# A gated cross-attention kernel: the row maximum's slots over both row halves of the array, and the key and value banks of layer 0 emptied by another engine

## The chip, the cores and the metric

One core of one Trainium2 chip. The metric is the device time of one execution in microseconds, as the median of several runs; lower is better.

## The reference

The input x is 16 x 256 x 128, the context 16 x 1601 x 128, all float32. Four blocks follow each other, each added to x through a gate:

```python
x = x + tanh(g_xattn[0]) * L0_xattn(layernorm(x), ctx, ctx, keep, Wq, bq, Wk, bk, Wv, bv, Wo, bo)
x = x + tanh(g_ffn[0])   * L0_ffn(layernorm(x), W_fc, ln_w, ln_b, W_proj)      # ternary weights
x = x + tanh(g_xattn[1]) * L1_xattn(ctx, ctx, layernorm(x), mask, Wq, Wk, Wv, Wo, bo)
x = x + tanh(g_ffn[1])   * L1_ffn(layernorm(x), router_w, w1, w3, w2)          # 8 experts, top 2
# attention, 16 heads of 8:  softmax(q k^T / sqrt(8) + mask) v, then the output product
```

Layer 0 masks whole keys, layer 1 has a mask for each query and key. The change touches the two attentions alone.

## The kernel before

A batch element has 256 queries (two tiles of 128), 1601 keys (13 tiles: twelve of 128 and one of 65) and 16 heads. Queries and keys are split into three bf16 parts, laid out in `qx` and `kx` so that one product over 52 rows gives the score of a head, with rows for the bias and for the negated row maximum (49 rows without the latter). Head pair p has its head j in rows 64j onward: j = 0 uses the lower 64 rows of TensorE's array, j = 1 the upper 64. These are the two row halves.

The attention runs as a pipeline over batch elements. The body for element b computes the exponentials and the values of b, the row maxima of b+1 (`mx_on`), the key and query projections of b+2 (`prep`), the values' projection of b+1 (`vals`), and the end of b-1 (`epi`). Bodies -2 and -1 only prepare, 0 to 13 do everything (`steady`), 14 has no `prep`, 15 no maxima. Every engine walks the same 52 steps `tau` (4 groups of two head pairs x 13 key tiles), that is 104 units u = 2 tau + j, and they meet through semaphores; each engine works strictly through its own program.

- **TensorE** (`pe_body`), in a step: in layer 1 the mask into both banks; the score unit 2 tau (two matmuls of 256 columns, half 0); the row-maximum slot of unit 2 tau, if it has one; the score unit 2 tau + 1 (half 1); the slot of that unit; the values of step tau - 2 (`values`, four outputs in four column groups, float32); then at most one extra job: a piece of K at steps 1, 2, 7, 8 (`AT_K`), of V at 15, 17, 19, 21 (`AT_V`), transposes or products at 3 to 6, 9, 11, 13, 30, and in layer 1 transposes of the mask at `AT_T`.
- **Score banks**: three (`NSB`). Scores and extra jobs take them in turn (`slot`). TensorE adds to `filled`; ScalarE (`act_body`) empties every one of them, in the same order, and adds to `evac`; TensorE's n-th bank waits until bank n-3 is empty.
- **Row maxima**: 64 slots a body, two buffers `rowmax` of two banks each. A slot (k, j, p, qt, half) is two matmuls of 401 keys for one head (`rowmax_slot`, line 386), both in the row half of that head, and one reduction on VectorE over the two banks: `tensor_reduce` to one value in layer 0 (line 628), a custom add-and-maximum with the mask in layer 1 (line 633). TensorE fills buffer k only when `rm_free` says that slot k-2 is reduced. In both layers the slots lie at units 13m + (0, 1, 3, 4, 6, 8, 9, 11); an even unit has a slot with j = 1, an odd one with j = 0. So 12 of the 52 steps have two slots (tau mod 13 = 0, 4, 8) and 40 have one.
- **VectorE** (`dve_body`) has the reductions, one small reduction of all maxima per half body (lines 618 and 655), the normalisation before the query projection (line 646) and the division of the last element's values (lines 638 and 640). It walks the units u.
- **GpSimd** splits maxima, queries and keys into parts (the keys after `kf_ready`), SyncE issues the DMAs that stage and place them.

The lines of the groups: 355 scores, 367 values, 344/346 mask, 479 K, 486 V, 528 exponential, 582 and 592 the emptying of K (layer 0) and V.

## Time and profile before

| | us |
|---|---|
| median of 3 runs | 3608.06 (3605.73 to 3625.34) |
| the profiled execution | 3593.29 |
| its span | 3591.5 |
| layer 0 attention, body -1 to 15, about | 92 to 1370 |
| layer 1 attention, body -1 to 15, about | 1640 to 3200 |

Busy time is what the hardware profiler recorded for each engine; a matmul's record overlaps its neighbours', so TensorE's share says where it has work in flight, not how fast it streams. The two feed-forward blocks (some 1370 to 1500 us and from 3200 us on) are the same in both kernels.

### The profile page before, as it was taken

How to read it: one execution, taken by the hardware profiler on the slowest of the kernel's cores; microseconds unless marked ns; L12 is line 12 of the kernel's file. 1: busy time of each engine (PE TensorE's matmuls, PEld its weight loads, DVE VectorE, ACT ScalarE, POOL GpSimd, SP SyncE). 2: the span in 40 equal slices, each digit the busy share in tenths (PEclk: the TensorE clock that was granted, in tenths of full speed). 3: DMA queues.
4: the chain of work that ended last, by engine and by line, in shares of the span. 5: the costliest groups of instructions: out<-in, count | busy, mean ns of one | idle time of the engine just before them, and what ended most of it. 6: DMA issues, size and time to landing. Idle time of an engine off the chain costs nothing. (4 is left out here: it accounts for less than half of the span.)

```text
span 3591.5 us, 81516 instructions
## 1 busy us (share of the span) xinstructions
PE 3300.7 (92%) x31648; PEld 1384.4 (39%) x31648; DVE 2351.4 (65%) x4267; ACT 2266.2 (63%) x4420; POOL 753.7 (21%) x675
## 2 busy tenths in 40 slices
PE   0999999999999996569999999999999999969999
PEld 0233333333333333323333333333333333326665
DVE  1788888888888845456666666666666666415555
ACT  0188888888888895415666666766666667742222
POOL 3132212232112202242212222222222121000000
PEclk7599999999999998858999999999999999989999
DMA  5424433344433300173333333444443333010000
GB/s 102 74 57 89 90 79 66 66 82 94 79 75 66 64 8 7 46 117 83 74 79 82 54 77 82 88 88 88 88 86 72 73 76 55 11 37 7 6 6 7
DMA packets 90088, 231.45 MB, mean 64 GB/s; under 512 B 16169, under 2 KB 50393, under 8 KB 83578
## 3 DMA queue, kind: packets, MB, share of 16 engines
q1 hardware_dynamic: 86650, 213.86, 30.2%
q10 hardware_dynamic: 3072, 12.59, 1.5%
q8 instruction: 245, 4.01, 0.5%
q14 instruction: 121, 0.99, 0.1%
HBM read 158.56 MB, written 54.92 MB: 59 GB/s over the span
## 5 line engine op out<-in xcount | busy, mean ns | idle before, releaser
L528 ACT ACTIVATE probs<-a_scores 128x512 f32<-128x512 f32 (+1 forms) x3328 | 1798.9, 597 | 469.6 <-PE a_scores L355 418.0
L633 DVE CUSTOM_DVE_ANT_1 a_masked<-a_rowmax,a_mbias 128x802 bf16<-128x802 f32 x1024 | 995.7, 992 | 574.1 <-PE a_rowmax L386 573.2
L628 DVE TENSOR_REDUCE a_mx<-a_rowmax 128x1 f32<-128x802 f32 x1024 | 986.1, 990 | 255.4 <-PE a_rowmax L386 243.8
L386 PE MATMUL a_rowmax<-kx,qx 49*128 49x401 bf16 x4096 | 1003.5, 348 | 93.2 <-PEq L379 76.4
L367 PE MATMUL a_pv<-probs,vx 128*9 128x256 f32 (+1 forms) x13344 | 1037.6, 383 | 2.5 <-issue 2.0
L355 PE MATMUL a_scores<-qx,kx 52*128 52x256 bf16 (+1 forms) x6656 | 1008.8, 274 | 5.8 <-issue 2.0
L355 PEld LDWEIGHTS a_scores<-qx,kx 52*128 52x128 bf16 (+1 forms) x6656 | 389.5, 96 | 655.9 <-ACT probs L528 286.8
L367 PEld LDWEIGHTS a_pv<-probs,vx 128*9 128x9 f32 (+1 forms) x13344 | 198.1, 88 | 448.6 <-issue 325.6
L386 PEld LDWEIGHTS a_rowmax<-kx,qx 49*128 49x128 bf16 x4096 | 286.1, 95 | 193.8 <-issue 83.5
L344 PE MATMUL a_scores<-a_mbiasT,ident_bf 64*64 64x512 bf16 x1536 | 313.9, 398 | 47.0 <-ACT probs L528 43.2
L664 POOL CAST a_nparts<-a_nm 128x16 bf16<-128x16 f32 x64 | 12.7, 198 | 1561.8 <-POOLq L675 1021.1
L346 PE MATMUL a_scores<-a_mbiasX,ident_bf 64*64 64x512 bf16 x1536 | 313.9, 402 | 0.0
L1265 ACT ACTIVATE f_sg<-f_pg 128x512 f32<-128x512 f32 x128 | 76.3, 597 | 244.8 <-PE f_pg L1224 244.8
L344 PEld LDWEIGHTS a_scores<-a_mbiasT,ident_bf 64*64 64x64 bf16 x1536 | 90.4, 103 | 321.1 <-ACT probs L528 302.7
L720 POOL TENSOR_SCALAR a_mbias<-a_mask_in 128x1601 bf16<-128x1601 int32 x32 | 180.2, 5632 | 2.4
L479 PE MATMUL a_scores<-a_ctxT,a_wk 128*128 128x400 f32 (+1 forms) x256 | 131.4, 601 | 47.5 <-PEq L477 47.5
L1337 DVE TENSOR_TENSOR f_hT<-f_pu,f_sg 128x512 f32<-128x512 f32 x128 | 88.5, 692 | 94.4 <-PE f_pu L1226 90.2
L1224 PE MATMUL f_pg<-f_xnT,f_w 128*128 128x512 f32 x256 | 135.7, 612 | 13.8 <-PEq L1241 11.4
L592 ACT COPY vx<-a_scores 128x512 f32<-128x512 f32 (+1 forms) x128 | 64.7, 506 | 125.3 <-PE a_scores L486 125.3
L486 PE MATMUL a_scores<-a_wv,a_ctxT 128*128 128x128 f32 (+1 forms) x832 | 133.8, 302 | 2.3 <-issue 2.3
L1235 PEld LDWEIGHTS f_po<-f_w,f_hT 128*128 128x128 f32 x1024 | 123.1, 192 | 26.8 <-issue 26.8
L1226 PE MATMUL f_pu<-f_xnT,f_w 128*128 128x512 f32 x256 | 133.0, 601 | 0.0
(139 smaller groups left out, 2270.6 us busy)
## 6 DMA issues: line engine op xcount, KB each, us to landing
key_parts<-a_kparts SPq DMA_DIRECT2D x64, 600.4 KB, 9.0
kx<-key_parts SPq DMA_DIRECT2D x128, 300.2 KB
...
kx<-key_parts SPq DMA_DIRECT2D x128, 200.1 KB
...
kx<-key_parts SPq DMA_DIRECT2D x128, 100.1 KB
qx<-query_parts SPq DMA_DIRECT2D x128, 96.0 KB
...
```

The costliest lines, as they stand in the source:

```text
L344: nc.tensor.matmul(scores[bank_a][rows, :], ident_bf[rows, rows], mbiasT[rows, par, t:t + 1, :].broadcast_to([64, 2, S]), start=True, stop ...
L346: nc.tensor.matmul(scores[bank_b][across, :], ident_bf[rows, rows], mbiasX[rows, par, t:t + 1, :].broadcast_to([64, 2, S]), start=True, st ...
L355: mm = nc.tensor.matmul(scores[bank][0:w, pp * S:(pp + 1) * S], kx[at:at + ROWS, par, p, t * P:t * P + w], qx[at:at + ROWS, par, p, :], st ...
L367: mm = nc.tensor.matmul(pv[at:at + DH + 1, 0:S], vx[0:w, of, t, 2 * (2 * g + pp) + j, :], probs[0:w, (2 * tau + j) % NPB, pp * S:(pp + 1) ...
L386: mm = nc.tensor.matmul(rowmax[k % 2][:, 512 * c:512 * c + RMW], qx[at:at + MAX_ROW, nxt, p, qt * P:(qt + 1) * P], kx[at:at + MAX_ROW, nxt ...
L486: mm = nc.tensor.matmul(scores[bank][0:w, (t - a) * D:(t - a + 1) * D], ctxT[:, nxt, t * P:t * P + w], wv[:, :], start=True, stop=True)
L528: nc.scalar.activation(probs[0:w, u % NPB, :], scores[bank][0:w, :], ACT.Exp, scale=SCALE)\
L628: nc.vector.tensor_reduce(mx[:, qt, j, p, half:half + 1], src, AX.XY, ALU.max)\
L633: nc.vector.tensor_tensor_reduce(masked[:, k % 2], src, over, 1.0, LOWEST, ALU.add, ALU.max, mx[:, qt, j, p, half:half + 1]).then_inc(rm_f ...
L720: ins = nc.gpsimd.tensor_scalar(mbias[:, par, qt, :], mask_in[:, qt, :], 0.0, MASKED, ALU.is_equal, ALU.mult)
L1224: nc.tensor.matmul(pg[k % 2][:, :], w1[:, e, c * P:(c + 1) * P], xnT[:, par, :], start=True, stop=True).then_inc(gates_ready, 1)
L1226: nc.tensor.matmul(pu[k % 2][:, :], w3[:, e, c * P:(c + 1) * P], xnT[:, par, :], start=True, stop=True).then_inc(ups_ready, 1)
```

## The change

1. **Layer 0, `spread_slots`**: the slots stay at the same units, but a slot is now (k, p, qt, quarter): the same 401 keys for both heads of the pair, one matmul in each row half, one bank each. `tensor_reduce` gives two values over the innermost axis, and `mx` holds four quarters. Each matmul adds to `rm_filled`, and VectorE waits for two a slot.
2. **Layer 1, `paired_slots`**: a slot is what it was; the units are 26m + (0, 1, 2, 4, 5, 8, 9, 11, 12, 13, 16, 17, 18, 20, 21, 25). Now 24 steps have two slots, 16 have one, and 12 have none (tau mod 13 = 3, 7, 11).
3. **Layer 0, bodies with exponentials (`by_dve`)**: VectorE empties the K and V banks, at the odd unit of their step behind that unit's reduction: `tensor_scalar` with the bias for K, `tensor_copy` for V. They have semaphores of their own, `filled_dve` and `evac_dve`; ScalarE counts the bank and goes on. VectorE signals `kf_ready` after the last piece of K, with a drain.

```diff
--- before.py
+++ after.py
@@ -53,10 +53,16 @@
 NRM = HP * 2 * QT * 2
 
 
-def rowmax_slots():
+def spread_slots():
+
+    units = [13 * m + o for m in range(8) for o in (0, 1, 3, 4, 6, 8, 9, 11)]
+    return {u: (k, k // 8, k // 4 % 2, k % 4) for k, u in enumerate(units)}
+
+
+def paired_slots():
 
     at, seen = {}, [0, 0]
-    units = [13 * m + o for m in range(8) for o in (0, 1, 3, 4, 6, 8, 9, 11)]
+    units = [26 * m + o for m in range(4) for o in (0, 1, 2, 4, 5, 8, 9, 11, 12, 13, 16, 17, 18, 20, 21, 25)]
     for k, u in enumerate(units):
         j = 1 - u % 2
         i = seen[j]
@@ -65,10 +71,11 @@
     return at
 
 
-ROWMAX = rowmax_slots()
 HALF_K = NRM // 2
 HALF_TAU = TAUS // 2
-assert all((k < HALF_K) == (p < HP // 2) == (u < UNITS // 2) for u, (k, j, p, qt, half) in ROWMAX.items())
+SPREAD, PAIRED = spread_slots(), paired_slots()
+assert all((k < HALF_K) == (p < HP // 2) == (u < UNITS // 2) for u, (k, p, *_) in SPREAD.items())
+assert all((k < HALF_K) == (p < HP // 2) == (u < UNITS // 2) for u, (k, j, p, *_) in PAIRED.items())
 
 
 def width(t):
...
+        slots = SPREAD if first else PAIRED
...
-        mx = sb("mx", [P, QT, 2, HP, 2], F32)
+        mx = sb("mx", [P, QT, 2, HP, 4 if first else 2], F32)
...
+        filled_dve = sem("filled_dve")
+        evac_dve = sem("evac_dve")
...
+        RM_FILLED = 2 if first else 1
...
@@ -320,16 +331,27 @@
 
         def pe_body(par, exp, mx_on, prep, vals, epi, s0):
             nxt = 1 - par
+            by_dve = first and exp
             count = [0]
-
-            def slot():
+            owners = []
+            filled_of = {False: filled, True: filled_dve}
+
+            def wait_evacuated(n):
+
+                if owners[n]:
+                    pe.wait_ge(evac_dve, sum(owners[:n + 1]))
+                else:
+                    pe.wait_ge(evac, NSB + n + 1 - sum(owners[:n + 1]))
+
+            def slot(dve_empties=False):
                 n = count[0]
-                pe.wait_ge(evac, n + 1)
+                if n < NSB:
+                    pe.wait_ge(evac, n + 1)
+                else:
+                    wait_evacuated(n - NSB)
                 count[0] = n + 1
+                owners.append(dve_empties)
                 return (s0 + n) % NSB
-
-            def wait_evacuated(n):
-                pe.wait_ge(evac, n + NSB + 1)
 
             def mask_units(tau, bank_a, bank_b):
                 t = tau % KT
...
@@ -372,8 +394,7 @@
                 mm.then_inc(pv_done, 1)
 
             def rowmax_slot(u):
-                k, j, p, qt, half = ROWMAX[u]
-                at = 64 * j
+                k, *what = slots[u]
                 if k == 0:
                     pe.wait_ge(parts_in[nxt][0], PARTS_IN)
                     pe.sem_inc(parts_in[nxt][0], -PARTS_IN)
@@ -381,12 +402,21 @@
                     pe.wait_ge(parts_in[nxt][1], PARTS_IN)
                     pe.sem_inc(parts_in[nxt][1], -PARTS_IN)
                 pe.wait_ge(rm_free, k + 1)
-                for c in range(2):
-                    o = (2 * half + c) * RMO
+                if first:
+                    p, qt, quarter = what
+                    banks = [(0, quarter), (1, quarter)]
+                else:
+                    j, p, qt, half = what
+                    banks = [(j, 2 * half), (j, 2 * half + 1)]
+                for c, (j, quarter) in enumerate(banks):
+                    rows, o = slice(64 * j, 64 * j + MAX_ROW), quarter * RMO
                     mm = nc.tensor.matmul(rowmax[k % 2][:, 512 * c:512 * c + RMW],
-                                          qx[at:at + MAX_ROW, nxt, p, qt * P:(qt + 1) * P],
-                                          kx[at:at + MAX_ROW, nxt, p, o:o + RMW], start=True, stop=True)
-                mm.then_inc(rm_filled, 1)
+                                          qx[rows, nxt, p, qt * P:(qt + 1) * P],
+                                          kx[rows, nxt, p, o:o + RMW], start=True, stop=True)
+                    if first:
+                        mm.then_inc(rm_filled, 1)
+                if not first:
+                    mm.then_inc(rm_filled, 1)
 
             slot_of = {}
             nmax = 0
...
@@ -475,17 +505,17 @@
                     if i == 0:
                         pe.wait_ge(ctx_in[par], 16)
                         pe.sem_inc(ctx_in[par], -16)
-                    bank = slot()
+                    bank = slot(by_dve)
                     nc.tensor.matmul(scores[bank][:, 0:KW[i]], wk[:, :], ctxT[:, par, KO[i]:KO[i] + KW[i]],
-                                     start=True, stop=True).then_inc(filled, 1)
+                                     start=True, stop=True).then_inc(filled_of[by_dve], 1)
                 if vals and tau in AT_V:
-                    bank = slot()
+                    bank = slot(by_dve)
                     a, b = VT[AT_V.index(tau)]
                     for t in range(a, b):
                         w = width(t)
                         mm = nc.tensor.matmul(scores[bank][0:w, (t - a) * D:(t - a + 1) * D],
                                               ctxT[:, nxt, t * P:t * P + w], wv[:, :], start=True, stop=True)
-                    mm.then_inc(filled, 1)
+                    mm.then_inc(filled_of[by_dve], 1)
                 if vals and not exp and tau == AFTER_V:
                     pe.drain().then_inc(v_done, 1)
                 if vals and not first and tau in AT_T:
...
                                                      mbias[:, nxt, qt, t * P:t * P + w], ident_bf[:, :])
                     mm.then_inc(filled, 1)
             n = count[0]
-            pe.wait_ge(evac, n)
-            pe.sem_inc(evac, -n)
+            taken = sum(owners)
+            assert not any(owners[n - NSB:])
+            pe.wait_ge(evac, n - taken)
+            pe.sem_inc(evac, taken - n)
+            if taken:
+                pe.wait_ge(evac_dve, taken)
+                pe.sem_inc(evac_dve, -taken)
             if exp:
                 pe.wait_ge(pv_free, GROUPS)
                 pe.sem_inc(pv_free, -GROUPS)
...
@@ -513,13 +548,19 @@
 
         def act_body(par, exp, mx_on, prep, vals, epi, s0):
             nxt = 1 - par
+            by_dve = first and exp
             count = [0]
+            left = [0]
 
             def slot():
                 n = count[0]
-                act.wait_ge(filled, n + 1)
+                act.wait_ge(filled, n - left[0] + 1)
                 count[0] = n + 1
                 return (s0 + n) % NSB
+
+            def leave_to_dve():
+                count[0] += 1
+                left[0] += 1
 
...
@@ -575,7 +616,9 @@
                     else:
                         nc.scalar.copy(qf[:, :], scores[bank][:, 0:S]).then_inc(evac, 1)
                     act.drain().then_inc(q_ready, 1)
-                if prep and tau in AT_K:
+                if by_dve and ((prep and tau in AT_K) or (vals and tau in AT_V)):
+                    leave_to_dve()
+                if prep and tau in AT_K and not by_dve:
...
@@ -604,30 +647,50 @@
                         act.dma_start(mbiasX[0:64, nxt], mbiasT[64:128, nxt, 0:KT - 1, :]).then_inc(mbias_crossed, 16)
                         act.dma_start(mbiasX[64:128, nxt], mbiasT[0:64, nxt, 0:KT - 1, :]).then_inc(mbias_crossed, 16)
             n = count[0]
-            if n:
-                act.sem_inc(filled, -n)
+            if n > left[0]:
+                act.sem_inc(filled, left[0] - n)
             if exp:
                 act.sem_inc(pv_done, -TAUS)
             return n
 
+        def slots_before(tau, exp, mx_on, prep, vals, epi):
+
+            n = 2 * min(tau + 1, TAUS) * exp
+            for on, places in ((epi, AT_E), (epi, (AT_A, AT_W)), (exp, (AT_MAX_B,)), (mx_on, (AT_MAX_A,)),
+                               (prep, (AT_XN, AT_Q)), (prep, AT_K), (vals, AT_V)):
+                n += sum(p < tau for p in places) * on
+            return n
+
         def dve_body(par, exp, mx_on, prep, vals, epi, b):
             nxt = 1 - par
+            by_dve = first and exp
+            taken = [0]
+            s0 = sum(slots_before(TAUS, **flags) for _, flags in before)
+            assert not first or slots_before(TAUS, **steady) % NSB == 0
+
+            def bank_at(tau):
+                taken[0] += 1
+                dve.wait_ge(filled_dve, taken[0])
+                return (s0 + slots_before(tau, exp, mx_on, prep, vals, epi)) % NSB
+
             for u in range(UNITS):
                 if mx_on and u == UNITS // 2:
                     dve.drain()
                     nc.vector.tensor_reduce(nm[:, 0], mx[:, :, :, 0:HP // 2, :], AX.X, ALU.max)\
                         .then_inc(mx_a_ready, 1)
-                if mx_on and u in ROWMAX:
-                    k, j, p, qt, half = ROWMAX[u]
+                if mx_on and u in slots:
+                    k, *what = slots[u]
                     if k == 0 and not first:
                         dve.wait_ge(mbias_ready, 1)
                         dve.sem_inc(mbias_ready, -1)
-                    dve.wait_ge(rm_filled, k + 1)
+                    dve.wait_ge(rm_filled, RM_FILLED * (k + 1))
                     src = rowmax[k % 2][:, :].rearrange("q (c k) -> q c k", c=2)[:, :, 0:RMW]
                     if first:
-                        nc.vector.tensor_reduce(mx[:, qt, j, p, half:half + 1], src, AX.XY, ALU.max)\
+                        p, qt, quarter = what
+                        nc.vector.tensor_reduce(mx[:, qt, :, p, quarter], src, AX.X, ALU.max)\
                             .then_inc(rm_free, 1)
                     else:
+                        j, p, qt, half = what
                         m = mbias[:, nxt, qt, 2 * half * RMO:2 * half * RMO + 2 * RMO + 1]
                         over = bass.AP(m.tensor, m.offset, [m.ap[0], (RMO, 2), (1, RMW)])
                         nc.vector.tensor_tensor_reduce(masked[:, k % 2], src, over, 1.0, LOWEST, ALU.add, ALU.max,
@@ -650,11 +713,28 @@
                                                       rstd[:, bass.ds((b + 2) * QT + qt, 1)],
                                                       ALU.subtract, ALU.mult)
                     ins.then_inc(xn_ready, 1)
+                tau = u // 2
+                if by_dve and prep and u % 2 and tau in AT_K:
+                    i = AT_K.index(tau)
+                    bank = bank_at(tau)
+                    nc.vector.tensor_scalar(kf[:, KO[i]:KO[i] + KW[i]], scores[bank][:, 0:KW[i]], bk[:, 0:1], None,
+                                            ALU.add).then_inc(evac_dve, 1)
+                    if i == 3:
+                        dve.drain().then_inc(kf_ready, 1)
+                if by_dve and vals and u % 2 and tau in AT_V:
+                    a, z = VT[AT_V.index(tau)]
+                    w = width(a)
+                    bank = bank_at(tau)
+                    nc.vector.tensor_copy(vx[0:w, nxt, a:z, :, 0:DH],
+                                          scores[bank][0:w, 0:(z - a) * D]
+                                          .rearrange("k (t h e) -> k t h e", h=H, e=DH)).then_inc(evac_dve, 1)
+            if taken[0]:
+                dve.sem_inc(filled_dve, -taken[0])
             if mx_on:
                 dve.drain()
                 nc.vector.tensor_reduce(nm[:, 1], mx[:, :, :, HP // 2:, :], AX.X, ALU.max)\
                     .then_inc(mx_b_ready, 1)
-                dve.sem_inc(rm_filled, -NRM)
+                dve.sem_inc(rm_filled, -RM_FILLED * NRM)
                 if not first:
                     dve.sem_inc(mbias_free, 1)
 

```

## Rows read from the trace of the kernel before

**Rows 1.** The page, part 1: busy us (share of the span) and instructions of each engine.

```profile
PE 3300.7 (92%) x31648; PEld 1384.4 (39%) x31648; DVE 2351.4 (65%) x4267; ACT 2266.2 (63%) x4420; POOL 753.7 (21%) x675
```

**Rows 2.** Busy time by stretch: layer 0 body, layer 1 body, layer 0's body -1.

```profile
core 0: us, PE busy (x) PEld busy (x) DVE busy (x) ACT busy (x) POOL busy (x), PEclk, DMA share, GB/s
700.72:776.73 76.01, 75.77 (x811) 29.04 (x811) 63.11 (x71) 63.56 (x125) 17.80 (x19) 1.00 0.40 78
1828.71:1926.33 97.62, 94.34 (x1022) 37.92 (x1022) 63.30 (x133) 66.95 (x129) 25.85 (x20) 1.00 0.41 81
92.00:163.50 71.50, 63.93 (x169) 17.16 (x169) 59.36 (x65) 6.23 (x12) 15.47 (x13) 0.52 0.51 89
```

**Rows 3.** VectorE's timeline, ends of two bodies of layer 0: start us, length us, line.

```profile
700.72 0.19 DVE L655 TENSOR_REDUCE a_nm<-a_mx 128x16 f32<-128x32 f32 x1
...
776.71 0.19 DVE L655 TENSOR_REDUCE a_nm<-a_mx 128x16 f32<-128x32 f32 x1
```

**Rows 4.** Groups by form, 300 to 1280 us: count, busy us, mean ns, idle before.

```profile
L628 DVE TENSOR_REDUCE a_mx<-a_rowmax 128x1 f32<-128x802 f32 x830 | 800.0, 990 | 160.8 <-PE a_rowmax L386 151.7
L528 ACT ACTIVATE probs<-a_scores 128x512 f32<-128x512 f32 x1244 | 668.6, 598 | 63.4 <-PE a_scores L355 29.9 <-issue 6.3
...
L582 ACT ACTIVATE a_kf<-a_scores,a_bk 128x400 f32<-128x400 f32 x36 | 21.5, 596 | 16.9 <-PE a_scores L479 16.9
```

**Rows 5.** TensorE's timeline in layer 0: two steps with one slot (odd, even).

```profile
701.68 0.40 PE L355 MATMUL a_scores<-qx,kx 52*128 52x256 bf16 x4
...
702.35 0.62 PE L367 MATMUL a_pv<-probs,vx 65*9 65x256 f32 x8
702.90 0.94 PE L479 MATMUL a_scores<-a_ctxT,a_wk 128*128 128x401 f32 x2
703.77 0.28 PE L355 MATMUL a_scores<-qx,kx 52*128 52x256 bf16 x1
703.78 0.34 PE L386 MATMUL a_rowmax<-kx,qx 49*128 49x401 bf16 x1
...
704.44 0.40 PE L367 MATMUL a_pv<-probs,vx 128*9 128x256 f32 x4
```

**Rows 6.** TensorE's timeline in layer 0: a step with two slots, VectorE idle.

```profile
715.00 0.28 PE L355 MATMUL a_scores<-qx,kx 52*128 52x256 bf16 x1
...
715.19 0.38 PE L386 MATMUL a_rowmax<-kx,qx 49*128 49x401 bf16 x2
715.36 0.27 PE L355 MATMUL a_scores<-qx,kx 52*128 52x256 bf16 x1
...
715.67 0.40 PE L367 MATMUL a_pv<-probs,vx 128*9 128x256 f32 x4
```

**Rows 7.** Timelines of VectorE and TensorE: a step with two slots, VectorE busy.

```profile
761.41 3.91 DVE L628 TENSOR_REDUCE a_mx<-a_rowmax 128x1 f32<-128x802 f32 x4
...
764.99 0.28 PE L355 MATMUL a_scores<-qx,kx 52*128 52x256 bf16 x1
...
765.38 0.34 PE L386 MATMUL a_rowmax<-kx,qx 49*128 49x401 bf16 x1
...
765.82 0.62 PE L367 MATMUL a_pv<-probs,vx 128*9 128x256 f32 x8
```

**Rows 8.** TensorE's timeline in layer 0's body 15, which has no row maxima.

```profile
1325.52 0.50 PE L355 MATMUL a_scores<-qx,kx 52*128 52x256 bf16 x4
...
1326.50 0.50 PE L355 MATMUL a_scores<-qx,kx 52*128 52x256 bf16 x4
```

**Rows 9.** TensorE's timeline in layer 1: with row maxima, then body 15 without.

```profile
1906.32 0.40 PE L344 MATMUL a_scores<-a_mbiasT,ident_bf 64*64 64x512 bf16 x1
...
1907.88 0.40 PE L344 MATMUL a_scores<-a_mbiasT,ident_bf 64*64 64x512 bf16 x1
...
3135.45 0.37 PE L344 MATMUL a_scores<-a_mbiasT,ident_bf 64*64 64x512 bf16 x1 [0.22 <-ACT probs L528]
...
3136.96 0.37 PE L344 MATMUL a_scores<-a_mbiasT,ident_bf 64*64 64x512 bf16 x1 [0.22 <-ACT probs L528]
```

**Rows 10.** Groups by form, VectorE, whole span: a 128x512 operation out of SBUF.

```profile
L997 DVE TENSOR_SCALAR f_hn<-f_h,f_hmv,f_hrs 128x512 f32<-128x512 f32 x32 | 17.5, 546 | 4.7 <-POOL f_hrs L1074 3.5 <-PEq L963 0.9
```

6 lines of the change are left out of this document (3 added, 3 removed).

## The prediction

> **What bounds the kernel now.** I read the page's busy shares first, then one batch of each attention with the stretch view, then single steps on the timeline. TensorE is busy 92% of the span [rows 1]; in a batch of layer 0 it is busy 75.8 of 76.0 us, at full clock, with VectorE at 63.1 and ScalarE at 63.6 [rows 2, 3]. A busy TensorE need not be at its peak, so I split the batch into its 52 steps (a step is one tau: two score units, 0 to 2 row-maximum slots, the value matmuls of two steps earlier, and in some steps one extra job). A step without an extra job is 0.67 us of scores and row maximum plus 0.55 us of values, 1.22 together [rows 5]. The reader is to see how the 0.67 comes about. A score matmul streams 256 columns, its neighbour starts 0.11 later; a row-maximum matmul streams 401, its neighbour starts some 0.17 later. Score unit j and its maxima use the rows of half j of the array only. In the step that begins at 703.77 the maximum of half 1 starts 0.01 behind the first score of half 0 [rows 5]: the halves run side by side. So a step costs its busier half plus a tail: 2 x 0.107 (scores) + 2 x 0.167 (one slot) = 0.55, and 0.12 until the values start. With the slot in either half, that is 0.67 [rows 5]; with two slots, one in each half, it is 0.67 too [rows 6]. A single slot today leaves the other half idle for 0.33 us. That is what the change goes for.
>
> Two more limits lie just below. **VectorE**: reductions back to back take 0.90 us a piece (four in 3.91, the last one 0.99 long) against 0.99 alone [rows 7, 4]; late in the batch it is the real limit of steps with two slots: the second slot starts at 765.38, 0.06 after the run of four reductions ends, and the step takes 0.83, not 0.67 [rows 7]. **ScalarE**: without row maxima a step takes 0.98 us in layer 0, with two exponentials in it [rows 8].
>
> **Part 1, layer 0, slots over both halves.** A slot keeps its two matmuls of 401 columns and its 802 elements for VectorE, but puts one matmul in each half. A half then streams 0.214 + 0.167 = 0.38 in a step with one slot, so the step falls by 0.167, from 1.22 to 1.055; one with two slots has 0.214 + 0.334 as before. Each batch has 40 steps with one slot and 12 with two. I sum it in two stretches of a batch, a step counted from the values of the step before, so with the extra job that stands between.
> - Steps 1 to 22 and 31, most with an extra job ahead (K, V, transposes, the output product): TensorE is the limit, as a key projection alone adds 0.87 [rows 5]. 18 of these 23 are single: 18 x 0.167 = 3.0. Three double ones (13, 17, 21) lose their 0.16 wait: 0.5. Sum 3.5.
> - The other 29 steps have no extra job. Per 13 steps today: 10 x 1.22 + 3 x 1.38 = 16.3 us. Afterwards TensorE needs 10 x 1.055 + 3 x 1.22 = 14.2, VectorE 16 x 0.90 = 14.4, ScalarE 13 x 0.98 and a copy of the value bank, some 13.2. The three are almost level, and a score unit must wait for the exponential one step back, so I put the loss between them at 0.4: 14.8. That saves 1.5 per 13 steps, 3.4 in 29.
>
> The trace has no two row-maximum matmuls in different halves that are issued one right behind the other. The nearest rows are the score and the maximum of rows 5, and the pair in rows 6: two maxima take 0.38 together, so the second, of the other half, starts about 0.04 behind the first. It also starts before the scores at 715.36, which are ahead of it in the program: each half takes its own work as it comes. Bounds of part 1 for a batch: a loss of 8.9 if they don't overlap at all (worked out under the rivals), a gain of 6.7 + 1.9 = 8.6 if every single step gives 0.167 and every double one its wait; I take 6.9.
> The Trainium skill, "TensorE: Matmul & The Clock Gate", Part 3, says matmuls start and end strictly in program order. By that rule a slot ahead of the second score unit would hold that unit back; rows 6 show the opposite here, so I follow the row, and keep the rule as a rival below.
>
> **Part 2, layer 0, VectorE empties K and V.** Eight banks a batch leave ScalarE, at 0.60 each for K [rows 4], about 4.5 us of 63.6. ScalarE is not the limit in these steps, except where an evacuation delays the exponentials of step 9; I credit 0.3. On VectorE 4 x K (128x401) and 3 x V (128x512) and a short one are added. No row shows it on VectorE from PSUM; from below stands the 128x512 of 0.55 out of SBUF, from above the 128x802 reduction of 0.99 [rows 10, 4]. Taken: 0.54 for K, 0.65 for V, 4.3 us a batch (bounds 3 and 8). VectorE then works 64 x 0.90 + 1.8 (its small jobs) + 4.3 + about 1 for drains = 65, in a batch of 69. The new wait: VectorE stands at the filled bank, with the next reduction behind it; but TensorE fills that bank ahead of the next slot anyway, so nothing is ready earlier. TensorE waits for the emptied bank only at its third bank from there, a full step later (1.05 us and more); VectorE has by then had the 0.87 of the projection to clear its queue. Steps 7 and 8 (two K banks, the normalisation, three reductions) load it most, about 4.8 against TensorE's 4.0; I charge 0.2 a batch.
> What moves with the last K bank is the signal to GpSimd, whose split and the DMAs behind it serve the batch after the next; a signal later by under 1 us stays hidden in the 69 us of a batch, and would cost that 1 us at most if it did not. The two small reductions of the maxima read 64 values in place of 32, a few hundredths of a us. No DMA is added.
> Layer 0 together: 3.5 + 3.4 + 0.3 - 0.2 = 7.0 a batch, 76.0 to 69.0. There are 15 batches with both exponentials and maxima: **105 us**. The batch ahead of them has only maxima, at the lower clock; VectorE is busy 59.4 of its 71.5 us [rows 2] and stays the limit; the shorter fill gives **2** (0 to 6).
>
> **Part 3, layer 1, slots regrouped.** Slots stay in one half each; 24 steps a batch have two instead of 12, 16 one instead of 40, 12 none. On TensorE alone a step without a slot saves 0.33: 12 x 0.33 = 4.0 a batch, the upper bound. But the step is 1.56 now and the step of the last batch, which has no maxima, still takes 1.51: TensorE idles 0.22 for the exponential [rows 9]. With three banks and the mask written first, the floor is 1.51. So the 8 plain ones of the 12 give 0.05 each. Step 7 carries a K projection (0.87), which fills that wait: it gives its 0.33. Step 11 gives about 0.18 (the wait there is for the later exponential), the other two nothing. Sum 0.40 + 0.33 + 0.18 = 0.9 a batch, **14 us** in 15 batches. Two slots in a step cost no more TensorE time than one (0.67), and VectorE, busy 63.3 of 97.6 us here [rows 2], takes the bunches: the densest bunch is 5 slots in 3 steps, 4.5 us of its work in 4.7. A loss is possible only if it falls behind there by a whole buffer, 0.9 us, which I don't expect. The last slot of each half batch comes one unit later, and with it the two small reductions, GpSimd's split and the transposed maxima; these are wanted 4 to 9 steps on, over 6 us.
>
> **Sum.** The profiled execution took 3593.3 us (span 3591.5). 3593.3 - 105 - 2 - 14 = 3472. The median of the runs is 14.8 above that execution; I keep the distance: **3487 us**, 3.4% faster.
>
> **Rivals.**
> - VectorE becomes the limit of layer 0. The reductions keep 0.99 in place of 0.90 (63.4), with 1.8 + 4.3 + 1 for the rest that is 70.5, and each K or V bank it empties late costs TensorE some 0.25: 72.5, a saving of 3.5. Then 15 x 3.5 + 5 = 57, 3551 us. For it: the waits of rows 7. Against it: 12.9 us of idle in 76.0, and back-to-back reductions at 0.90 wherever it is behind. Chance 15%. The Trainium skill speaks for this one: "TensorEngine Tiling (Array Packing)", PSUM Bottleneck, warns that tiling speeds up TensorE but not the emptying of PSUM.
> - Layer 1 gives all of its TensorE time, 4.0 a batch: 46 us more, 3441 us. Against it: rows 9. Chance 6%.
> - Starts in program order, inside layer 0: a single slot in an even unit then costs 0.72 in place of 0.67, in an odd one 0.61, a double 0.90. Over 20, 20 and 12 steps that is about 1.5 a batch slower, 22 us, less the 19 of layer 1 and of ScalarE's relief: 3611 us. Against it: rows 6. Chance 5%. This is the rule of "TensorE: Matmul & The Clock Gate" in the Trainium skill, quoted above.
> - **Slower**: the two matmuls of a slot do not overlap, since both write all 128 partitions of one rowmax tile at once. A single slot in an even unit then costs 0.21 (scores) + 0.33 (both maxima) + 0.21 (scores) + 0.12 (tail) = 0.88 in place of 0.67; one in an odd unit stays; a double costs 1.22 in place of 0.67. 20 x 0.21 + 12 x 0.55 less 1.9 of waits is 8.9 a batch: 15 x 8.9 - 14 = 120 slower, 3728 us. It decides as soon as the second matmul of a slot starts over 0.1 behind the first. Against it: score and maximum of different halves also write all partitions, in different banks, side by side [rows 5]. Chance 4%.
> - **Slower**, a second way: VectorE is two reductions behind at each K and V bank, so TensorE stands 1.3 us eight times a batch: 10.4 against 7, 51 us less 14, 3645 us. Rows 2 leave VectorE too much idle time. Chance 3%.
>
> **Numbers.** The forecast has 67%. Faster by over 0.5% (18 us, about what a measurement of this kernel can tell from no change): 67 + 15 + 6 = 88%. Within: 5%. Slower: 4 + 3 = 7%. The range for 8 in 10 takes in the layer 0 bounds of 3.5 and 8.6 a batch, and part of layer 1's: 3440 to 3555.
>
> **What would show it.** In layer 0: the two row-maximum matmuls of a slot start within 0.02 us of each other in the timeline; a step with one slot is 1.05 to 1.15 us; successive nm reductions are 69 us apart; VectorE is busy over 94% of a batch; its two new operations take 0.5 to 0.65 us; ScalarE falls to about 59 us. In layer 1: steps without a slot at 1.51, with TensorE idle 0.22 for the exponential, and a batch about 1 us shorter. I am wrong if VectorE's idle time vanishes while TensorE waits for it, or if layer 1's plain steps fall below 1.5.

## The result and the profile after

The changed kernel takes **3518.6 us** (median of 4 runs, 3510.5 to 3526.6) against 3611.6 in the runs of the kernel before beside it (3605.7 to 3625.3): ratio 0.974, 95% interval 0.971 to 0.978. So it is 93 us faster by medians. Its profiled execution took 3516.8 us, its span 3515.0.

The page, part 1, of the changed kernel, in answer to [rows 1], and its busy time by stretch (columns as in [rows 2]): layer 0's body -1, a body of layer 0, a body of layer 1.

```profile
PE 3156.4 (90%) x31648; PEld 1351.9 (38%) x31648; DVE 2373.3 (68%) x4383; ACT 2196.8 (62%) x4304; POOL 754.1 (21%) x675
```

```profile
92.00:155.30 63.30, 42.17 (x162) 13.70 (x160) 56.90 (x65) 5.62 (x11) 15.45 (x13) 0.55 0.53 87
735.44:807.11 71.67, 70.66 (x810) 28.12 (x810) 65.93 (x79) 59.15 (x117) 17.85 (x19) 1.00 0.42 83
1752.40:1850.00 97.60, 92.40 (x1038) 37.22 (x1035) 63.11 (x134) 67.49 (x130) 25.81 (x20) 1.00 0.41 81
```

The layer 0 body runs from 735.4 to 807.1, 71.7 us in place of 76.0; VectorE is busy 92% of it (83% before) and ScalarE 59.2. VectorE's groups by form, 305 to 1166 us (twelve bodies), as in [rows 4]:

```profile
L690 DVE TENSOR_REDUCE a_mx<-a_rowmax 128x2 f32<-128x802 f32 x768 | 727.4, 989 | 44.7 <-PE a_rowmax L413 36.3
L728 DVE COPY vx<-a_scores 128x512 f32<-128x512 f32 x36 | 24.9, 692 | 19.5 <-PE a_scores L516 19.5
L720 DVE TENSOR_SCALAR a_kf<-a_scores,a_bk 128x400 f32<-128x400 f32 x36 | 22.7, 630 | 1.6
```

The reduction costs what it did (0.99). The two new operations take 0.69 (V) and 0.63 (K).

Where the 76.5 us between the two profiled executions lie (the distances between the small reductions that end the bodies, as in [rows 3]):

| stretch | forecast | measured |
|---|---|---|
| layer 0, body -1 | -2 | -8.2 |
| layer 0, 15 bodies | -105 | -62.9 |
| from there to layer 1's bodies | 0 | -4.2 |
| layer 1, 15 bodies | -14 | -0.1 |
| the rest | 0 | -1.1 |

The forecast's 121 became 76.5. The execution of before that stood under the forecast (3593.3) was 18 below the median of its kernel's later runs, the one of after only 2 below its own, which is why the medians show 93. That distance is chance, and it brought the forecast nearer: from profiled execution to profiled execution it is 44.8 too low (3472 against 3516.8), by the medians 31.6.

**A step in layer 0.** TensorE's timeline of the changed kernel, a step with one slot (from 774.56), then one with two (from 775.62), with VectorE and the weight load that waits:

```profile
774.56 0.29 PE L377 MATMUL a_scores<-qx,kx 52*65 52x256 bf16 x1
...
775.06 0.62 PE L389 MATMUL a_pv<-probs,vx 128*9 128x256 f32 x8
775.62 0.28 PE L377 MATMUL a_scores<-qx,kx 52*128 52x256 bf16 x1
775.63 0.34 PE L413 MATMUL a_rowmax<-kx,qx 49*128 49x401 bf16 x1
775.74 0.34 PE L377 MATMUL a_scores<-qx,kx 52*128 52x256 bf16 x2
775.85 0.33 PE L413 MATMUL a_rowmax<-kx,qx 49*128 49x401 bf16 x1
775.92 0.27 PE L377 MATMUL a_scores<-qx,kx 52*128 52x256 bf16 x1
776.26 0.34 PE L413 MATMUL a_rowmax<-kx,qx 49*128 49x401 bf16 x2
776.53 0.62 PE L389 MATMUL a_pv<-probs,vx 128*9 128x256 f32 x8
```

```profile
775.21 0.99 DVE L690 TENSOR_REDUCE a_mx<-a_rowmax 128x2 f32<-128x802 f32 x1
...
776.25 0.10 PEld L413 LDWEIGHTS a_rowmax<-kx,qx 49*128 49x128 bf16 x2 [0.35 <-DVE a_mx L690]
```

The single step takes 1.06 (774.56 to 775.62), the 1.055 forecast. The second slot's two matmuls, one in each row half, start together (x2 in 0.34 from 776.26; one alone is 0.34 too). But they wait: VectorE's reduction of the slot before the last, in the same buffer, ends at 775.21 + 0.99 = 776.20, and only then is the buffer free. Values to values the step takes 776.53 - 775.06 = 1.47, where I had 1.22. The slot's matmul in the upper half starts at 775.63, ahead of the second score matmul of the lower half (in the row from 775.74), which precedes it in the program. So the two matmuls of a first slot do not start together: the one in the lower half starts at 775.85, 0.22 later, behind that half's own two scores. Each half streams its own work in turn; the two halves are busy at the same time, which is what the 1.055 needs.

**A step in layer 1.** A step without a slot (from 1839.86; its values at 1840.52), then one with two:

```profile
1839.31 0.62 PE L389 MATMUL a_pv<-probs,vx 128*9 128x256 f32 x8
...
1840.52 0.62 PE L389 MATMUL a_pv<-probs,vx 128*9 128x256 f32 x8
1841.37 0.37 PE L366 MATMUL a_scores<-a_mbiasT,ident_bf 64*64 64x512 bf16 x1 [0.22 <-ACT probs L569]
...
1842.38 0.40 PE L389 MATMUL a_pv<-probs,vx 128*9 128x256 f32 x4
```

Values to values the step without a slot takes 1.21, below the 1.51 that I called its floor; the next takes 1.86 and holds TensorE's wait for the exponential. Together 3.07, for 2 x 1.56 = 3.12 before [rows 9].

### The profile page after: what moved, and what is told of

It is laid out like the page before. It is cut to its first block and busy times, and to the rows that moved or that the text cites. A ratio compares the mean times of both kernels' runs of the same rounds, so it can differ in the third digit from the quotient of the medians.

```text
span 3515.0 us, 81546 instructions
## 1 busy us (share of the span) xinstructions
PE 3156.4 (90%) x31648; PEld 1351.9 (38%) x31648; DVE 2373.3 (68%) x4383; ACT 2196.8 (62%) x4304; POOL 754.1 (21%) x675
## 5 line engine op out<-in xcount | busy, mean ns | idle before, releaser
L696 DVE CUSTOM_DVE_ANT_1 a_masked<-a_rowmax,a_mbias 128x802 bf16<-128x802 f32 x1024 | 981.1, 991 | 586.1 <-PE a_rowmax L413 579.9
L690 DVE TENSOR_REDUCE a_mx<-a_rowmax 128x2 f32<-128x802 f32 x1024 | 967.6, 989 | 116.4 <-PE a_rowmax L413 106.0
L413 PE MATMUL a_rowmax<-kx,qx 49*128 49x401 bf16 x4096 | 892.0, 347 | 120.4 <-PEq L400 75.0
L377 PE MATMUL a_scores<-qx,kx 52*128 52x256 bf16 (+1 forms) x6656 | 942.0, 275 | 3.9 <-PEq L427 3.6
L377 PEld LDWEIGHTS a_scores<-qx,kx 52*128 52x128 bf16 (+1 forms) x6656 | 352.8, 96 | 576.5 <-ACT probs L569 256.3
L1417 DVE TENSOR_TENSOR f_hT<-f_pu,f_sg 128x512 f32<-128x512 f32 x128 | 88.5, 691 | 93.1 <-PE f_pu L1306 89.5
L516 PEld LDWEIGHTS a_scores<-a_wv,a_ctxT 128*128 128x128 f32 (+1 forms) x832 | 103.7, 194 | 57.1 <-ACT probs L569 51.3
```

The lines of the kernel that those rows point to most:

```text
L377: mm = nc.tensor.matmul(scores[bank][0:w, pp * S:(pp + 1) * S], kx[at:at + ROWS, par, p, t * P:t * P + w], qx[at:at + ROWS, par, p, :], st ...
L413: mm = nc.tensor.matmul(rowmax[k % 2][:, 512 * c:512 * c + RMW], qx[rows, nxt, p, qt * P:(qt + 1) * P], kx[rows, nxt, p, o:o + RMW], start ...
L516: mm = nc.tensor.matmul(scores[bank][0:w, (t - a) * D:(t - a + 1) * D], ctxT[:, nxt, t * P:t * P + w], wv[:, :], start=True, stop=True)
L690: nc.vector.tensor_reduce(mx[:, qt, :, p, quarter], src, AX.X, ALU.max)\
L696: nc.vector.tensor_tensor_reduce(masked[:, k % 2], src, over, 1.0, LOWEST, ALU.add, ALU.max, mx[:, qt, j, p, half:half + 1]).then_inc(rm_f ...
```

## The experiments

A "batch" is the distance between the ends of successive bodies, the median of the profiled execution; layer 1's is that of its regular bodies. In most kernels most of its bodies are regular, but three to nine are longer, by 1 to 10 us (once by 20), so the sum of its 15 bodies stands beside it.

| kernel | median us | ratio (95%) | L0 batch | L1 batch | L1, 15 bodies |
|---|---|---|---|---|---|
| before | 3611.6 | | 76.0 | 97.8 | 1481.6 |
| after | 3518.6 | 0.974 (0.971-0.978) | 71.7 | 97.6 | 1481.5 |
| a_spread_only | 3544.3 | 0.984 (0.980-0.989) | 72.1 | 97.8 | 1491.3 |
| b_dve_only | 3608.2 | 1.001 (0.998-1.004) | 75.9 | 97.8 | 1489.5 |
| c_paired_only | 3606.3 | 0.999 (0.996-1.001) | 77.3 | 97.6 | 1484.7 |
| ab_layer0_only | 3539.3 | 0.982 (0.978-0.986) | 71.7 | 97.8 | 1491.9 |
| half_reduce | 3480.4, one run | | 68.9 | 97.6 | 1474.0 |
| late_second | 3515.4 | 0.973 (0.971-0.976) | 71.5 | 97.6 | 1475.8 |
| late_second_l1old | 3539.0 | 0.978 (0.974-0.981) | 71.5 | 97.8 | 1502.1 |
| half_exp_l1 | 3459.0, one run | | 71.7 | 93.1 | 1426.9 |
| balanced | 3507.6 | 0.971 (0.967-0.975) | 71.3 | 97.6 | 1475.1 |
| balanced_early | 3525.9 | 0.977 (0.974-0.981) | 72.1 | 97.6 | 1482.6 |
| pad_l1old | 3550.7 | 0.982 (0.976-0.987) | 71.7 | 97.8 | 1505.4 |
| pad_after | 3532.8 | 0.978 (0.973-0.983) | 71.7 | 97.6 | 1483.1 |

The ratios are each to the runs of before made beside them, whose medians went from 3601 to 3614.

### The parts, one at a time

Slots over both halves alone:

```diff
-            by_dve = first and exp
+            by_dve = False
     # and layer 1's slots at the old units
```

> Layer 0's slots over both row halves, nothing else: ScalarE still empties all banks, layer 1 keeps its old units. Theory A (the buffer): a step with one slot falls from 1.22 to 1.05 us, but a step with two slots rises from 1.38 to about 1.47, because its second slot waits until VectorE has read the buffer of the step before; some 3.8 us a batch of 76.0, with the body without exponentials 65 us faster in all, ratio about 0.982. Theory B (my forecast): steps with two slots 1.22, 6.9 us a batch, 105 us, ratio 0.971. Theory C (the gain comes from the emptying by VectorE): within 20 us of before.

Measured: a batch of 72.1, 3.9 less than before: 3.9 x 15 = 58 of the 64 us by medians. This part is nearly all of the gain.

VectorE empties K and V, with the old slots:

```diff
-        slots = SPREAD if first else PAIRED
+        slots = PAIRED        # at the old units in both layers
```

> VectorE empties the K and V banks of layer 0, nothing else; the row maxima keep their old slots. TensorE streams as much as before in each step, so theory A and my forecast both expect only step 9 to gain (0.2 to 0.3 us) and about 0.2 lost at banks that VectorE empties late: a layer 0 batch of 75.7 to 76.2 us, within 6 us of before. If VectorE's extra 5.3 us (0.63 and 0.69 a piece) were to be paid in time, the batch would be 78 to 81 us and the kernel 30 to 75 us slower.

Measured: 0.1 a batch, and no difference in the time. The exponentials do come sooner: from the values of step 9 to those of step 10 it falls from 1.80 to 1.37. But behind the V pieces of steps 15 and 19, VectorE is behind at the slots of steps 17 and 21, and these rise from 1.38 to 1.53. Gain and loss are both there and cancel. Beside the spread slots it brings 72.1 to 71.7; the medians 3544.3 and 3539.3 overlap in their runs.

The regrouped units with the old slots, in both layers:

```diff
-    units = [13 * m + o for m in range(8) for o in (0, 1, 3, 4, 6, 8, 9, 11)]
+    units = [26 * m + o for m in range(4) for o in (0, 1, 2, 4, 5, 8, 9, 11, 12, 13, 16, 17, 18, 20, 21, 25)]
```

> The regrouped units in both layers with the old slots, nothing else. Layer 1: my forecast said 0.9 us a batch, 14 us; the trace of after says 0.2 a batch, so 0 to 5 us, because the steps after a step without a slot take 1.85 instead of 1.56 (ScalarE) and others 1.61 (VectorE's buffer). Layer 0 gets the same units here: 12 steps without a slot at 0.98 at best, against 24 with two slots that wait for VectorE, 1.38 or more; I expect layer 0 to lose 1 to 4 us a batch, so the kernel 10 to 60 us slower in layer 0, with layer 1 read by itself.

Measured: layer 0 loses 1.3 a batch (19 us) where the bunches meet VectorE, yet the kernel stays level, so by subtraction some 20 us came back elsewhere, layer 1 being the other part changed, though its regular batch gains only 0.2. Its profiled execution does not show them: its 15 bodies of layer 1 sum to 1484.7, against 1481.6 before.

The changed kernel without its part in layer 1:

```diff
     # paired_slots()
-    units = [26 * m + o for m in range(4) for o in (0, 1, 2, 4, 5, 8, 9, 11, 12, 13, 16, 17, 18, 20, 21, 25)]
+    units = [13 * m + o for m in range(8) for o in (0, 1, 3, 4, 6, 8, 9, 11)]
```

> The changed kernel with layer 1's old units. Theory A: layer 1 gains next to nothing from the regrouping, so this runs within 5 us of the changed kernel, a layer 1 batch at 97.8 against 97.6 us, ratio to before about 0.975. My forecast: 14 us slower than the changed kernel, ratio 0.979. Layer 0 batches stay at 71.7 us.

Measured: 3539.3, 20.7 above the changed kernel. Regular batches explain 15 x 0.2 = 3 of them. The rest is looked for below.

### What holds the batch of layer 0 at 71.7

```diff
-  nc.vector.tensor_reduce(mx[:, qt, :, p, quarter], src, AX.X, ALU.max)
+  nc.vector.tensor_reduce(mx[:, qt, :, p, quarter], src[:, :, 0:RMW // 2], AX.X, ALU.max)
```

> The changed kernel, where VectorE's reduction in layer 0 reads only the first 200 of the 401 columns of each bank (the maxima are then those of half the keys). TensorE's work is as in the changed kernel. Theory A (the second slot of a step waits until VectorE has read the buffer of the step before, through to its end 0.99 us later): the reduction ends some 0.42 us earlier, the wait is gone, a step with two slots takes 1.22 to 1.3 in place of 1.47, and a layer 0 batch falls from 71.7 to 67.5 to 68.5 us. Rival: the 1.47 is TensorE's own (four row-maximum matmuls in two pairs with a score unit between cost more than their streams): it stays at 1.4 or more and the batch above 71.

The stretch view of one body of this kernel, and the step of 775.62 above in its trace:

```profile
720.30:789.20 68.90, 67.99 (x794) 27.61 (x788) 41.04 (x77) 57.77 (x115) 17.79 (x19) 1.00 0.47 86
```

```profile
773.69 0.62 PE L389 MATMUL a_pv<-probs,vx 128*9 128x256 f32 x8
...
774.55 0.27 PE L377 MATMUL a_scores<-qx,kx 52*128 52x256 bf16 x1
774.65 0.34 PE L413 MATMUL a_rowmax<-kx,qx 49*128 49x401 bf16 x2
774.92 0.40 PE L389 MATMUL a_pv<-probs,vx 128*9 128x256 f32 x4
```

With reductions of 0.57 us the second slot starts 0.10 behind the last score instead of 0.34, the step takes 1.23, and the batch 68.9. So 2.8 us a batch are VectorE's. That 68.9 is also nearly the 69.0 forecast is partly luck: from values to values the 29 steps without an extra job take 32.5 here, for a forecast of 33.1, and the other 23 take 36.4, for 35.9. Some waits stay even with the short reductions: the steps 28, 29, 41 and 42 take 1.11 to 1.31 in both kernels. No run tells what they wait for.

Can the wait be hidden by order? First, the second slot of a step behind the values:

```diff
-                if mx_on and 2 * tau + 1 in slots:
+                if mx_on and 2 * tau + 1 in slots and not late:
                     rowmax_slot(2 * tau + 1)
 ...
                 values(tau - LAG)
+                if late:
+                    rowmax_slot(2 * tau + 1)
```

> The changed kernel, where in layer 0, in a step with two slots, TensorE issues the second one behind the values of that step instead of ahead of them, so that the 0.55 us of values cover the wait for the buffer. Theory A: a step with two slots falls from 1.47 to 1.22 to 1.35, 12 of them a batch, less what the next slot then waits; a layer 0 batch of 69 to 70.5 us, 20 to 40 us in all, ratio to before 0.963 to 0.969. Rival (VectorE's throughput is the limit, not the place of the wait): the time moves into the following steps, the batch stays at 71.3 to 71.7.

```profile
775.19 0.62 PE L389 MATMUL a_pv<-probs,vx 128*9 128x256 f32 x8
775.74 0.34 PE L413 MATMUL a_rowmax<-kx,qx 49*128 49x401 bf16 x2
775.92 0.38 PE L377 MATMUL a_scores<-qx,kx 52*128 52x256 bf16 x4
776.54 0.34 PE L413 MATMUL a_rowmax<-kx,qx 49*128 49x401 bf16 x2 [0.24 <-DVE a_mx L693]
```

The same step no longer waits (its second slot is at 775.74, behind the values). The slot of the next step does, at 776.54: it needs the other buffer, and VectorE's reduction of the double step's first slot runs from 775.50 to 776.49. 71.5: the wait moved by a step. The same with the old units in layer 1:

> As late_second, with layer 1's units as before the change. By the regular batches (97.8 against 97.6 us) the regrouping of layer 1 is worth 3 us. By the medians so far (the changed kernel against the one with layer 0's part alone, and the regrouping alone against before, of which layer 0 loses 18 us) it is worth some 20 us, which must then lie in the irregular batches, where TensorE stands idle with nothing to wait for. This run against late_second tells which: 3 us or 15 to 25 us slower.

3539.0, as ab_layer0_only: the order of layer 0's slots is worth nothing beside the difference of 20 us from layer 1, which shows a second time.

Second, other steps: in the first half of the batch two slots only where TensorE has an extra job, the second of them behind the values.

```diff
-    units = [13 * m + o for m in range(8) for o in (0, 1, 3, 4, 6, 8, 9, 11)]
+    twice = (5, 9, 11, 13, 17, 21)
+    units = [2 * t + j for t in range(26) for j in ((0, 1) if t in twice else (1,))]
+    units += [13 * m + o for m in range(4, 8) for o in (0, 1, 3, 4, 6, 8, 9, 11)]
```

> The changed kernel with the slots of layer 0 moved inside the first half batch: steps with two slots only where TensorE has an extra job behind them (steps 5, 9, 11, 13, 17, 21), one slot in each other step, and in this half the second slot of such a step behind the values. VectorE then has an extra job's time for each second reduction. If it is VectorE's lateness at the buffer that costs the doubles 0.25 to 0.4 us, the first half batch falls from 40.9 to about 39.6 us and the batch from 71.7 to about 70.4: 1.3 x 15 = 20 us less than the changed kernel, about 3497 us, ratio 0.968 to 0.970 against the kernel before. If VectorE's total work sets the half batch (32 reductions x 0.90 + 8 emptied banks x 0.66 + 1.8 = 35.9, far under 40.9, so it should not), or if any step with two slots costs the same wherever it stands, the batch stays at 71.7 and the time at about 3517, ratio 0.974.

Measured: 71.3, not 70.4. It is the fastest of the complete kernels by its median, 3507.6, but its interval overlaps those of the changed kernel and of late_second; 0.4 x 15 = 6 us is what its batches give. Then both slots ahead of the values again:

> The slots of layer 0 placed as in the kernel that put them beside the extra jobs (two in steps 5, 9, 11, 13, 17 and 21 of the first half batch, one elsewhere), but both slots of a step ahead of the values again, as in the changed kernel. There the single steps 12, 16 and 20 fell from 1.41, 1.53 and 1.53 to 1.05 us, while the steps with two slots, the second one behind the values, rose by 0.23 to 0.28 each, and the first half batch stayed at 40.9. Theory 1: this rise is the second slot's own place behind the values, where nothing runs beside it. Then the doubles return to the changed kernel's 1.69, 2.14 and 1.42 (steps 13, 17, 21), the first half batch falls by 5 x 0.25 to about 39.7 and the batch from 71.3 to about 70.1: 15 x 1.2 = 18 us less than that kernel, ratio about 0.966. Theory 2: the rise is VectorE's lateness, and a double costs TensorE the wait in either order; then the batch stays at 71.3 and the ratio at 0.971.

(The stretches that this text names for 12, 16 and 20 run from the values of these steps to the next values and hold the first slots of steps 13, 17 and 21, which have two.) They came back as in the changed kernel: from values to values, in us,

| from step | before | after | half_reduce | late_second | balanced | balanced_early |
|---|---|---|---|---|---|---|
| 12 | 1.38 | 1.41 | 1.22 | 1.05 | 1.05 | 1.46 |
| 13 | 1.86 | 1.69 | 1.69 | 1.97 | 1.97 | 1.69 |
| 16 | 1.38 | 1.53 | 1.23 | 1.05 | 1.05 | 1.53 |
| 17 | 2.31 | 2.14 | 2.14 | 2.41 | 2.41 | 2.14 |

The slot behind the values gives 0.48 in one stretch and takes 0.27 in the next. Theory 1 has its doubles back and loses all the same, since the waits return ahead of them: also in the stretch from step 10 to the doubled step 11, which takes 1.80 in place of balanced's 1.12. The batch is 72.1. Four orders, 71.3 to 72.1; shorter reductions, 68.9. The price belongs to VectorE, and an order only says which step pays.

### Layer 1: what is late next in a regular batch

```diff
-  nc.scalar.activation(probs[0:w, u % NPB, :], scores[bank][0:w, :], ACT.Exp, scale=SCALE)
+  nc.scalar.activation(probs[0:w, u % NPB, 0:2 * S if first else S], scores[bank][0:w, 0:2 * S if first else S], ACT.Exp, scale=SCALE)
```

> The changed kernel, where layer 1's exponentials cover only the first 256 of 512 columns of each score bank (the other half of the weights is stale). Theory: the 0.33 us that a step without a slot saves on TensorE is given back in the next step (1.85 in place of 1.56), because the mask of the step after waits for the exponential. With shorter exponentials the next step stays at 1.56, and a layer 1 batch falls from 97.6 to about 94 us or less. Rival: VectorE's buffers cause the 1.85; then it stays and the batch is 97 or more.

Measured: 97.6 to 93.1. The step behind one without a slot falls from 1.85 to 1.64, so 0.21 of the 0.29 given back is the exponential's. The twelve steps of that kind give 2.9 of the 4.5 us; the rest comes from other steps, so the forecast of 94 or less was met in part for another reason. The steps at 1.61 stay at 1.61, so they are not the exponential's; their timeline speaks for VectorE. Its timeline in the changed kernel, with TensorE's step from 1838.54 below:

```profile
1837.81 0.99 DVE L696 CUSTOM_DVE_ANT_1 a_masked<-a_rowmax,a_mbias 128x802 bf16<-128x802 f32 x1
```

```profile
1838.54 0.28 PE L377 MATMUL a_scores<-qx,kx 52*128 52x256 bf16 x1
...
1838.73 0.48 PE L413 MATMUL a_rowmax<-kx,qx 49*128 49x401 bf16 x2
...
1839.05 0.33 PE L413 MATMUL a_rowmax<-kx,qx 49*128 49x401 bf16 x1
1839.31 0.62 PE L389 MATMUL a_pv<-probs,vx 128*9 128x256 f32 x8
```

The values follow the first score by 0.77, where 0.67 is usual. The second slot's first matmul, the later of the two in the row from 1838.73, starts at 1838.87, 0.07 behind the end of the third reduction in a row (1838.80), and the slot's last one at 1839.05. No run shortens these reductions, so VectorE as the cause is read from this step and not tested.

### Layer 1: the other 18 us

In every kernel some bodies of layer 1 are longer. TensorE's timeline, then the stretch view, in ab_layer0_only, in a body of 106.6 us:

```profile
2787.68 1.05 PE L516 MATMUL a_scores<-a_wv,a_ctxT 128*128 128x128 f32 x7
2793.58 0.37 PE L516 MATMUL a_scores<-a_wv,a_ctxT 128*128 128x128 f32 x1 [4.86 <-issue]
```

```profile
2786.00:2788.00 2.00, 2.00 (x26) 0.97 (x23) 1.44 (x5) 1.49 (x3) 0.00 (x0) 1.00 0.99 82
2788.00:2792.00 4.00, 0.72 (x7) 0.64 (x6) 0.93 (x4) 0.00 (x0) 0.00 (x0) 1.00 0.84 87
2792.00:2800.00 8.00, 6.42 (x40) 2.01 (x40) 2.00 (x4) 2.76 (x5) 0.00 (x0) 0.51 0.94 345
2800.00:2804.00 4.00, 4.00 (x34) 2.20 (x35) 1.00 (x2) 1.67 (x3) 0.00 (x0) 0.71 0.04 14
```

TensorE stops between the seventh and the eighth matmul of one V piece for 4.86 us, with nothing to wait for ("issue"). The DMA engines are busy 0.84 to 0.99 of the time. The granted clock, 1.00 until then, is 0.50 (1.2 of 2.4 GHz) afterwards, for 10 us. The queues from 2788 to 2793 (packets, MB, share of 16 engines):

```profile
q1 hardware_dynamic: 131, 0.63, 82.5%
q8 instruction: 1, 0.02, 2.6%
```

One packet of the instruction queue passes in 5 us, beside data that fills the engines. That reads as a TensorE that ran out of instructions; the profile does not show it directly. If so, the place in the instruction stream matters, and a padding moves the stalls:

```diff
                 pe.sem_inc(evac, NSB)
+                if not first:
+                    for _ in range(64):
+                        pe.sem_inc(evac, 1)
+                        pe.sem_inc(evac, -1)
```

> The kernel with the changed layer 0 and the old grouping of slots in layer 1 (3539 us), with 128 semaphore increments (64 pairs of +1 and -1, no data, no work) for TensorE's sequencer at the start of layer 1. They cost a microsecond or two at most by themselves. Theory 1: the stalls of TensorE in layer 1's irregular batches (5 to 9 us in the twelfth, then half clock) hang on where its instruction stream stands when the DMA engines are full; the padding shifts that, so the stalls move to other bodies or shrink, and the sum of layer 1's bodies changes by 5 to 20 us either way from 1492. Theory 2: they hang on how layer 1's slots are grouped; then the stall stays in the same body, the sum stays within 1490 to 1502 and the time at about 3539 to 3541.

> The changed kernel with the same 128 semaphore increments at the start of layer 1. Theory 1 (place in the instruction stream): a stall of 5 to 9 us appears in a body that had none, or one of the present ones goes, and the time moves by 5 to 20 us from 3518, possibly up to that of the kernel with the old grouping (3539). Theory 2 (grouping of the slots): the bodies keep their lengths, the sum of layer 1 stays between 1474 and 1482 and the time at 3518 to 3520.

Measured: the padding itself delayed layer 1 by 16 us, not by one or two: TensorE's idle time ahead of layer 1's first projection, in the changed kernel and in the padded one:

```profile
1440.11 1.68 PE L509 MATMUL a_scores<-a_ctxT,a_wk 128*128 128x401 f32 x2 [25.48 <-PEq L507]
```

```profile
1459.78 1.68 PE L509 MATMUL a_scores<-a_ctxT,a_wk 128*128 128x401 f32 x2 [41.46 <-PEq L507]
```

41.46 - 25.48 = 16.0. The stalls did move. The lengths of layer 1's bodies in order, counted from 0, the longer ones in bold:

| kernel | bodies 1 to 13 |
|---|---|
| ab_layer0_only | 97.8 97.8 **102.4** 97.8 98.3 **99.8** 97.8 98.8 **103.1** 97.8 98.7 **106.6** 97.8 |
| pad_l1old | **99.2** 97.8 97.8 98.3 **103.3 107.8 103.9 103.6** 98.3 **99.5** 97.8 97.8 **101.3** |
| after | 97.6 97.6 **102.0** 97.7 97.9 97.6 97.6 98.3 **99.1** 97.6 98.9 97.6 **107.7** |
| pad_after | **101.0 99.9** 97.6 98.7 97.6 97.8 **100.6** 97.6 **99.7** 97.6 97.6 98.4 97.6 |

The unpadded kernels share bodies 3 and 9; with padding body 3 is regular in both. So theory 1 is right on where: the place in the stream decides it, though the padding also moves layer 1 by 16 us, and no run separates the two. On how much, theory 2 holds as well: less the 16 us, the medians are 3534.7 and 3516.8, against 3539.3 and 3518.6 without padding. The distance between old and new grouping is 18 us with it and 21 without. In the profiled executions the 15 bodies sum to 1474 to 1485 in the six complete-exponential kernels with the new grouping listed without padding, and to 1482 to 1502 in the five with the old one. One body makes much of the difference: body 12 takes 103.0 to 106.6 in these five, with a stall of 2.0 to 4.9 us each, and 97.6 to 97.8 in five of the six; in the sixth, c_paired_only, it takes 103.2. What in the grouping shortens the stalls is open: no run tells whether it is the order of the instructions, or how far TensorE is ahead when the data transfers come.

Not every long body begins with such a stall. The longest of the changed kernel (body 13, 107.7) begins on ScalarE, which issues the two transfers of the mask itself. The first rows are from a regular body, the others from body 13, with the matmul that then waits:

```profile
2806.76 0.62 ACTq L648 DMA_DIRECT2D a_mbiasX<-a_mbiasT  x1
...
2905.24 1.93 ACTq L648 DMA_DIRECT2D a_mbiasX<-a_mbiasT  x1
...
2908.01 0.60 PE L366 MATMUL a_scores<-a_mbiasT,ident_bf 64*64 64x512 bf16 x1 [1.98 <-ACT probs L569]
```

The second transfer takes ScalarE 1.93 us to issue in place of 0.62, the exponentials behind it are late, TensorE waits 1.98 for them, and its granted clock is then 0.50 for 20 us. Body 6 of pad_l1old (107.8; 1.90) and bodies 1, 2, 9 and 14 of pad_after (1.30 to 1.75) are of this kind. So the padding changed more than the stalls with nothing to wait for, and what makes these issues slow is open too.

## Why the prediction was right or wrong

3518.6 lies in the range of 3440 to 3555, and the sign was right; the value was 32 us too low. The range held it because of the bound for layer 0.

- **Single slot 1.22 to 1.055**: right for TensorE's work. Of the 22 single steps without an extra job 16 take 1.05 to 1.07, the others 1.11 to 1.31. The sign that I gave for it, both matmuls of a slot within 0.02 us, holds for the second slot of a step alone (776.26, both); in a first slot they are 0.22 apart, and by the letter of the rival "don't overlap" (over 0.1 apart) it would have been accepted. The time shows that the halves overlap, so this rival falls, and the one of starts in program order (the Trainium skill, "TensorE: Matmul & The Clock Gate", Part 3) too: a slot's matmul at 775.63 is ahead of a score matmul that precedes it in the program. The measurement decides here. That rival's sum doesn't come out of its own terms either: 20 x 0.05 - 20 x 0.06 + 12 x 0.23 is 2.6 a batch, or 0.7 less the waits of the double steps, not 1.5.
- **"VectorE 16 x 0.90 = 14.4 ... I put the loss between them at 0.4: 14.8"**: the term that failed. From values to values the 29 steps without an extra job take 34.1 us a batch, 15.3 per 13 steps; so they give 2.4 where I had 3.4. Five of the seven double steps take 1.46 to 1.50, two take 1.22. I added VectorE's work as if it could run without gaps. With two buffers the second slot of a step waits for the end of the reduction of the slot two before it. The price of a reduction was right, 0.90 back to back; but the row that I gave for it, four in 3.91, holds an idle 0.13 and gives 0.97 by itself. The next row of that timeline shows the 0.90 (1.89 - 0.99):

```profile
765.55 1.89 DVE L628 TENSOR_REDUCE a_mx<-a_rowmax 128x1 f32<-128x802 f32 x2 [0.23 <-PE a_rowmax L386]
```

- **"Three double ones (13, 17, 21) lose their 0.16 wait"**, and the whole 3.5 of the steps with extra jobs: wrong, 39.5 to 37.6, so 1.9. The stretches into them stayed at 1.41 to 1.53, where half_reduce has 1.22 to 1.23: the same wait for VectorE. That VectorE now empties the V piece ahead of two of them adds little, for a_spread_only, where ScalarE does it, has 1.46 there.
- **Part 2**: its parts were right in kind (0.43 gained behind step 9, 0.15 lost twice), its operations were longer than taken: 0.63 for 0.54, 0.69 for 0.65, 4 x 0.63 + 3 x 0.69 + 0.28 = 4.9 us a batch for 4.3. Net 0.1 alone, 0.4 beside the spread slots.
- **The rival "VectorE becomes the limit"** had 72.5 a batch, with 15%; 71.7 is nearer to it than to my 69.0. By the whole time neither is nearer (3551 and 3487). half_reduce shows that VectorE holds the batch, but neither of the rival's terms did it: the reductions keep to 0.90 where they follow each other, VectorE still has idle time (65.9 busy of 71.7), and the late banks of 0.25 each at K and V were not it, as a_spread_only, without these, has 72.1. Of my signs of being wrong one came true in full, steps of layer 1 below 1.5, and one in part: TensorE waits for VectorE, whose idle time fell from 12.9 to 5.7 us. The warning of the Trainium skill, "TensorEngine Tiling (Array Packing)", PSUM Bottleneck, agrees with the trace: TensorE fills the two banks of a second slot in 0.34, VectorE empties them in 0.99.
- **Body -1, "VectorE ... stays the limit"**: wrong. At half clock TensorE was busy 63.9 of 71.5 us [rows 2], now 42.2 of 63.3. The reductions came 1.03 apart (median) while TensorE needed both matmuls in one half; now they come 0.90 apart, back to back. Over the 64 slots that gave 8.2, not 2.
- **Layer 1, regular batch**: 0.9 forecast, 0.2 measured. The floor of 1.51 holds for a pair of steps, not for one: 1.22 and 1.85. The 0.05 to 0.1 for a pair is there for seven of the eight plain ones, and step 7's 0.33 too (2.19 to 1.85); step 11's 0.18 is not (1.56 to 1.22, then 2.18 to 2.53). The loss I didn't expect, VectorE behind in the bunches, takes 0.05 in each step at 1.61 (read from one step, not tested).
- **Layer 1 as a whole**: 14 forecast, 21 measured by medians. That is near in size by luck, for the reason is another. The two profiled executions show none of it (0.1); over the unpadded kernels with complete exponentials the 15 bodies sum to 1479 on average with the new grouping and to 1491 with the old, so some 9 of these 12 us are in the irregular bodies. I had looked at one regular body, and left the irregular ones out.
